# Feed-forward of a decoder layer: the activations turned by transposing DMAs, and the down projection two tiles behind

## What was changed

y and h are no longer turned by TensorE into PSUM and copied out by ACT. SyncE issues a transposing DMA from SBUF to SBUF for y (128x512), and two for h (halves of 128x1024), as soon as each is quantised. The quantised tiles and h_t have two buffers, and so has the PSUM bank of the down projection, which now runs two tiles behind, between chunks 1 and 2. Of quantising h, DVE keeps the low half and ACT takes the high half. The residual step of DVE is split into a scaling on ACT and an addition on POOL. The order on DVE changes: statistics and aggregate of tile i + 2 come earlier, its normalisation after chunk 2's product. Inner weight chunks 1 to 3 are issued after the first turn of y, and SyncE's program has no loop any more.

```diff
-            body(-1)
-            body(0)
-            body(1)
-            with engine.Fori(1, NT // 2 - 1) as j:
+            for i in range(-1, 4):
+                body(i)
+            with engine.Fori(2, NT // 2 - 2) as j:
                 body(2 * j, parity=0)
                 body(2 * j + 1, parity=1)
-            body(NT - 2)
-            body(NT - 1)
-            body(NT)
+            for i in range(NT - 4, NT + 2):
+                body(i)
...
+            def load_inner_weights(c):
                 for m, w in enumerate((gate_w, up_w)):
                     sp.dma_start(w[:, :, c * 512:(c + 1) * 512], pieces[:, :, c, m, :]).then_inc(inner_w_loaded[c], 16)
 
+            def turn_y(i, p):
+
+                if not first_use(i):
+                    sp.wait_ge(up_filled, 4 * i - 4)
+                sp.wait_ge(y_q_ready, i + 1)
+                sp.dma_start_transpose(y_t[p][:], y_q[p][:]).then_inc(y_t_loaded[p], 16)
+
+            def turn_h(i, p, ready, half, chunks, loaded):
+
+                if not first_use(i):
+                    sp.wait_ge(down_filled, i - 1)
+                sp.wait_ge(ready, i + 1)
+                sp.dma_start_transpose(h_t[p][:, chunks, :], h_q[p][:, half]).then_inc(loaded[p], 16)
...
+                p, before2, before, here, ahead, ahead2, ahead3 = stages(i, parity)
+                static = parity is None
+                if static and i == -1:
+                    load_inner_weights(0)
+                if here and ahead3:
+
+                    sp.wait_ge(y_ready, i + 1)
+                    sp.dma_start(x_in[1 - p][:], tile_rows(x2, i + 3)).then_inc(x_loaded[1 - p], 16)
+                if ahead:
+                    turn_y(i + 1, 1 - p)
+                if static and i == -1:
+                    for c in range(1, NC):
+                        load_inner_weights(c)
                     sp.dma_start(down_w[:], w_ternary[:, 2 * D:3 * D].rearrange("(c p) n -> p c n", p=128)
                                  ).then_inc(down_w_loaded, 16)
                 if before:
-                    sp.wait_ge(out_ready, i)
-                    sp.dma_start(tile_rows(out, i - 1), x_out[1 - p][:]).then_inc(out_stored[1 - p], 16)
-
-            whole_run(sp, body)
+                    turn_h(i - 1, 1 - p, low_q_ready, low, low_chunks, low_t_loaded)
+                    turn_h(i - 1, 1 - p, high_q_ready, high, high_chunks, high_t_loaded)
+                if before2:
+                    sp.wait_ge(out_ready, i - 1)
+                    sp.dma_start(tile_rows(out, i - 2), x_out[p][:]).then_inc(out_stored[p], 16)
+                if here:
+
+                    sp.dma_start(x_res[p][:], tile_rows(x2, i)).then_inc(res_loaded[p], 16)
+
+            for i in range(-1, NT + 2):
+                body(i)
...
+            def residual(i, p):
+
+                pool.wait_ge(res_loaded[p], load_count(i, p))
+                if not first_use(i):
+                    pool.wait_ge(out_stored[p], load_count(i, p) - 16)
+                pool.wait_ge(down_read, i + 1)
+                nc.gpsimd.tensor_tensor(x_out[p][:], down_out[p][:], x_res[p][:], ALU.add).then_inc(out_ready, 1)
+
...
+            def quantise_high(i, p):
+
+                act.wait_ge(h_rounded, 2 * i + 2)
+                if not first_use(i):
+                    act.wait_ge(high_t_loaded[p], load_count(i, p) - 16)
+                nc.scalar.activation(h_q[p][:, high], h_round[:, high], ACT.Identity, bias=unround_bias[:]
+                                     ).then_inc(high_q_ready, 1)
...
+            def scale_out(i, p):
+
+                act.wait_ge(down_filled, i + 1)
+                act.wait_ge(scale_down_ready, i + 1)
+                if not first_use(i):
+                    act.wait_ge(out_ready, i - 1)
+                nc.scalar.activation(down_out[p][:], down_psum[p][:], ACT.Identity, scale=scale_down[p][:]
+                                     ).then_inc(down_read, 1)
 
             def body(i, parity=None):
-                p, before, here, ahead, ahead2 = stages(i, parity)
+                p, before2, before, here, ahead, ahead2, ahead3 = stages(i, parity)
                 if here:
                     silu(i, p, 0)
                 if ahead:
                     round_y(i + 1)
                 if before:
-                    round_h(i - 1, 1 - p, 0)
-                    round_h(i - 1, 1 - p, 1)
+                    round_h(i - 1, 1 - p, low)
+                    round_h(i - 1, 1 - p, high)
+                    quantise_high(i - 1, 1 - p)
                 if here:
                     silu(i, p, 1)
+                if before2:
+                    scale_out(i - 2, p)
+                if here:
                     silu(i, p, 2)
-                if before:
-                    turn_h(i - 1, 0)
-                    turn_h(i - 1, 1)
-                if ahead:
-                    turn_y(i + 1, 1 - p)
-                if here:
                     silu(i, p, 3)
 
...
             def scales_h(i, p):
 
                 dve.wait_ge(h_step, 2 * i + 2)
+                if not (isinstance(i, int) and i == 0):
+                    dve.wait_ge(h_rounded, 2 * i)
                 nc.vector.reciprocal(scale_h[:], h_unit[:]).then_inc(scale_h_ready, 1)
-                nc.vector.tensor_tensor(scale_down[p][:], h_unit[:], w_mean[:, 2:3], ALU.mult)
-
-            def quantise_h(i, n):
-                dve.wait_ge(h_rounded, 2 * i + n + 1)
-                nc.vector.tensor_scalar(h_q[:, n * 1024:(n + 1) * 1024], h_round[:, n * 1024:(n + 1) * 1024],
-                                        ROUND, None, ALU.subtract).then_inc(h_q_ready, 1)
-
-            def residual(i, p):
-                dve.wait_ge(res_loaded[p], load_count(i, p))
-                if not (isinstance(i, int) and i < 2):
-                    dve.wait_ge(out_stored[p], load_count(i, p) - 16)
-                dve.wait_ge(down_filled, i + 1)
-                nc.vector.scalar_tensor_tensor(x_out[p][:], down_psum[:], scale_down[p][:], x_res[p][:], ALU.mult,
-                                               ALU.add).then_inc(out_ready, 1)
+                if not first_use(i):
+                    dve.wait_ge(down_read, i - 1)
+                nc.vector.tensor_tensor(scale_down[p][:], h_unit[:], w_mean[:, 2:3], ALU.mult
+                                        ).then_inc(scale_down_ready, 1)
+
+            def quantise_low(i, p):
+                dve.wait_ge(h_rounded, 2 * i + 1)
+                if not first_use(i):
+                    dve.wait_ge(low_t_loaded[p], load_count(i, p) - 16)
+                nc.vector.tensor_scalar(h_q[p][:, low], h_round[:, low], ROUND, None, ALU.subtract
+                                        ).then_inc(low_q_ready, 1)
 
             def body(i, parity=None):
-                p, before, here, ahead, ahead2 = stages(i, parity)
+                p, before2, before, here, ahead, ahead2, ahead3 = stages(i, parity)
                 if parity is None and i == -1:
                     largest_y(0)
-                    nc.vector.tensor_copy(identity_bf[:], identity[:]).then_inc(consts_ready, 1)
                     unit_y(0)
                     scales_y(0, 0)
                 if here:
                     inner(i, p, 0)
                 if ahead:
-                    quantise_y(i + 1)
+                    quantise_y(i + 1, 1 - p)
                 if here:
                     largest(i, p, 0)
                 if before:
-                    quantise_h(i - 1, 0)
-                    quantise_h(i - 1, 1)
+                    quantise_low(i - 1, 1 - p)
+                if ahead2:
+                    statistics(i + 2, p)
+                    dve.wait_ge(bn_step, i + 2)
                 if here:
                     inner(i, p, 1)
                 if ahead2:
-                    statistics(i + 2, p)
+                    aggregate(p)
                 if here:
                     largest(i, p, 1)
-                if ahead2:
-                    dve.wait_ge(bn_step, i + 2)
-                if here:
                     inner(i, p, 2)
-                if ahead2 and here:
-                    aggregate(p)
-                if here:
-                    largest(i, p, 2)
-                    inner(i, p, 3)
-                if ahead2 and not here:
-                    aggregate(p)
-                if here:
-                    largest(i, p, 3)
-
                 if ahead2:
                     normalise(i + 2, p)
                 if here:
-                    largest_h(i)
+                    largest(i, p, 2)
                 if ahead2:
                     largest_y(i + 2)
                 if here:
-                    unit_h(i)
+                    inner(i, p, 3)
                 if ahead2:
                     unit_y(i + 2)
                 if here:
-                    scales_h(i, p)
+                    largest(i, p, 3)
                 if ahead2:
                     scales_y(i + 2, p)
-                if before:
-                    residual(i - 1, 1 - p)
```

(153 more changed lines are left out.)

6 lines of the change are left out of this document (removed).

## What the kernel has to compute

```python
def _act_quant(x):
    scale = 127.0 / jnp.clip(jnp.max(jnp.abs(x), axis=-1, keepdims=True), 1e-05)
    return jnp.clip(jnp.round(x * scale), -128.0, 127.0) / scale

def _bitlinear(x, w):
    return jnp.einsum('bsi,oi->bso', _act_quant(x), _weight_quant(w))   # w: three levels

def _L0_ffn_ref(x, w_gate, w_up, w_down):          # 512 -> 2048 -> 512
    gate = jax.nn.silu(_bitlinear(x, w_gate))
    up = _bitlinear(x, w_up)
    return _bitlinear(gate * up, w_down)

x = x + _L0_ffn_ref(_layernorm(x), w_gate, w_up, w_down)
```

## Baseline

| | before |
|---|---|
| measured time, median of 3 runs | 1545.49 us (1544.51 to 1549.44) |
| span of the profiled execution | 1543.9 us |
| PE / DVE / ACT / POOL busy over the whole span | 91% / 68% / 51% / 43% |
| DVE product ff_h (L1676), 128x512 | 747 ns, x112 |
| DVE maximum ff_h_max (L1682), 128x512 | 680 ns, x112 |
| DVE maximum ff_y_max (L1649) | 686 ns, x28 |
| DVE normalise tile_y (L1643) | 546 ns, x27 |
| DVE quantise ff_h_q (L1701), 128x1024 | 693 ns, x56 |
| DVE residual ff_x_out (L1709) | 751 ns, x28 |
| ACT Silu (L1594), 128x512 | 688 ns, x112 |
| ACT round ff_h_round (L1585), 128x1024 | 1229 ns, x56 |
| ACT copies ff_h_t (L1603) / ff_y_t (L1599) | 1014 ns, x56 / 603 ns, x28 |

### Profiler output for the unedited kernel

The page is one execution under the profiler, slowest core; times in us unless marked ns, Lnnn a source line. Parts: engine busy times, 40 slices in busy tenths (PEclk is TensorE's granted clock), DMA queues, the critical chain, the costliest instruction groups (busy, mean ns, idle before and its releaser), DMA issues. The chain is left out here.

```text
span 1543.9 us, 29929 instructions
## 1 busy us (share of the span) xinstructions
PE 1412.4 (91%) x10322; PEld 1123.6 (73%) x10322; DVE 1045.2 (68%) x1986; ACT 785.3 (51%) x2035; POOL 671.0 (43%) x735
## 2 busy tenths in 40 slices
PE   5899999999999998858999999999999699999998
PEld 4788888888788886547989989899888255555553
DVE  5777777777777776336665556656664688898895
ACT  3555656665565566324333443333432476676764
POOL 3666666666666665225544555445542111111110
PEclk9999999999999999978999999999999899999999
DMA  6666666666666666275566555665552621211211
GB/s 200 158 158 157 156 149 155 155 155 156 155 155 155 155 150 163 85 203 140 173 190 205 158 156 179 194 193 153 166 171 64 221 74 61 76 67 61 82 61 42
DMA packets 110032, 220.32 MB, mean 143 GB/s; under 512 B 12496, under 2 KB 43712, under 8 KB 109984
## 3 DMA queue, kind: packets, MB, share of 16 engines
q1 hardware_dynamic: 109984, 219.70, 50.8%
HBM read 132.61 MB, written 28.31 MB: 104 GB/s over the span
## 5 line engine op out<-in xcount | busy, mean ns | idle before, releaser
L1059 POOL TENSOR_TENSOR ca_ctx_lo<-ca_ctx_raw,ca_ctx_hi 125x3072 fp32r<-125x3072 f32 x16 | 110.6, 6912 | 240.7 <-ACT ca_ctx_hi L1121 240.7
L349 ACT ACTIVATE sa_probs<-sa_scores,sa_neg_max 112x224 f32<-112x224 f32 x256 | 119.2, 466 | 161.5 <-DVE sa_neg_max L478 161.5
L282 POOL TENSOR_TENSOR sa_probs<-sa_probs,sa_rsums 112x896 f32<-112x896 f32 x64 | 114.3, 1787 | 96.1 <-DVE sa_rsums L483 96.1
L272 POOL TENSOR_TENSOR sa_swapped<-sa_swapped,sa_sin 128x448 f32<-128x448 f32 x64 | 75.6, 1182 | 153.2 <-DVE sa_swapped L466 153.1
L1316 PE MATMUL ca_bank<-ca_pt_hi,ca_ctx_hi 125*128 125x224 f32 x384 | 111.0, 289 | 30.3 <-DVE ca_pt_lo L1242 30.3
L487 DVE COPY sa_probs_t<-sa_turned 112x336 f32<-112x336 f32 x128 | 64.2, 502 | 104.3 <-PE sa_turned L668 104.3
L1594 ACT ACTIVATE ff_gate<-ff_gate_psum,ff_scale_gate 128x512 f32<-128x512 f32 x112 | 74.3, 688 | 102.4 <-PE ff_gate_psum L1791 94.9
L42 POOL TENSOR_TENSOR tile_tmp<-tile_mean_var,tile_newton 128x1 f32<-128x1 f32 x28 | 5.4, 192 | 271.0 <-DVE tile_mean_var L1638 260.5
L1791 PE MATMUL ff_gate_psum<-ff_gate_w,ff_y_t 128*128 128x512 bf16 x448 | 116.4, 383 | 4.4 <-DMA ff_up_w<-w_ternary 4.4
L1797 PE MATMUL ff_up_psum<-ff_up_w,ff_y_t 128*128 128x512 bf16 x448 | 115.9, 381 | 0.0
L1054 POOL TENSOR_TENSOR ca_ctx_t_lo<-ca_ctx_t_raw,ca_ctx_t_hi 128x3000 fp32r<-128x3000 f32 (+1 forms) x16 | 106.1, 6632 | 18.5 <-ACT ca_ctx_t_hi L1117 18.5
(11 more groups left out here) (181 smaller groups left out, 4467.4 us busy)
## 6 DMA issues: line engine op xcount, KB each, us to landing
sa_stacked<-sa_parts SPq DMA_DIRECT2D x512, 112.0 KB, 2.3
ca_ctx_t_raw<-in_context_t SPq DMA_DIRECT2D x16, 1500.0 KB, 14.4
ca_ctx_raw<-in_context SPq DMA_DIRECT2D x16, 1500.0 KB
sa_w_raw<-in_w_pieces SPq DMA_DIRECT2D x16, 768.0 KB, 5.2
ca_w_piece<-in_w_pieces SPq DMA_DIRECT2D x16, 768.0 KB, 10.2
x_in<-in_x SPq DMA_DIRECT2D x16, 448.0 KB, 3.9
sa_x_res<-in_x SPq DMA_DIRECT2D x16, 448.0 KB, 4.8
x<-sa_x_out SPq DMA_DIRECT2D x16, 448.0 KB, 5.8
```

Of the source, the lines that this page charges most:

```text
L272: nc.gpsimd.tensor_tensor(swapped[c % 2][:], swapped[c % 2][:], sin[:], ALU.mult).then_inc(rope_product, 1)
L282: nc.gpsimd.tensor_tensor(probs[gp][:, :, 0:2 * T], probs[gp][:, :, 0:2 * T], late, ALU.mult)
L349: nc.scalar.activation(probs[gp][:, h, 0:2 * T], scores[0:T, h, 0:2 * T], ACT.Exp, bias=neg_max[gp][:, G + h:G + h + 1], accum_out=sums[gp ...
L1059: nc.gpsimd.tensor_tensor(ctx_lo[:], ctx_raw[:], ctx_hi[:].bitcast(F32), ALU.subtract).then_inc(ctx_ready, 1)
```

## Timing with the edit

Change in run time: +1.7%.

The changed kernel takes 1574.38 us (median of 4 runs, 1573.53 to 1575.13), against 1547.01 us for the kernel before in the same runs: a ratio of 1.0174, 95% interval 1.0159 to 1.0189. It is slower by 27 us. The profiled execution has a span of 1572.6 us, 28.7 us more than before.

What follows compares the result with a forecast made beforehand. The prediction took a ring through ACT, DVE and POOL, 11.3 to 11.4 us a tile, as the bound: 3 us gained, 5 us lost at the start and 2 us at the end, net +4 to +5 us, so 1550 us, range 1522 to 1580.

Steps and rivals of the forecast that it cites:

- slower as the likeliest side: Whole kernel: chances 0.48 slower, 0.20 within 0.3%, 0.32 faster.
- 3 us gained in between: Feed-forward tiles between start and end: a period nearly the old one, 28 x 0.1 us, gives back 3 us.
- the sum: Links across ACT, DVE and POOL: 2.36 + 1.18 + 0.69 + 0.75 + 2.46 + 3.9 = 11.3 us a tile.
- the upper end of the range: Whole kernel: 1580 us; only DMAs under about 60 GB/s were named as making it much slower.
- TensorE was the limit: Feed-forward stage: 11.48 us a tile on TensorE, 1.12 us of it transposes; moving them leaves 10.36 us of matmuls.
- A ring of ACT, DVE and POOL: Feed-forward stage: dependent work from one scale of h to the next sets the period, 11.3 us, 11.4 with hand-overs.
- four large DVE operations: DVE, aggregate to normalisation, 2.46 us: four filled it before; now one maximum and one product, so about 1 us waiting.
- The normalisation takes 0.55 us: DVE, after the way through POOL: 0.55 us, within the about 3.9 us to the next scale of h.
- The start loses 5 us and the end 2 us: Stage ends: weights issued after the first y is quantised, 5 us; last tile's DMA, scaling and POOL addition, 2 us.
- the late weights: Stage start: pieces 1 to 3 of the inner weights are issued only once the first y is quantised.
- The DMAs have slack: Transposing DMAs, 640 KB a tile: some 8 us of slack each tile; under about 60 GB/s they would bind.

## Review

### Why the prediction was right in direction and short by 24 us

The forecast was 1550 us, in a range of 1522 to 1580, with slower as the likeliest side; measured were 1574.38 us. The main cause of the slowdown is that the normalisation on DVE runs beside the residual addition that the change gave to POOL. It goes from a mean of 546 to 1431 ns, and it lies in a ring of dependent work, a chain across ACT, DVE and POOL from one operation back to the same one of the next tile, that has taken over from TensorE. With one edit, POOL's addition made to wait for the normalisation, the kernel took 1549.87 us.

The direction was in part luck. The forecast had the slowdown come from the start and the end alone, 7 us, with 3 us gained in between; measured, the tiles in between lost 19.7 us. Nothing in the sum leads to the upper end of the range, in which the measured time lies. With the addition made to wait, the kernel was slower than the one before by only 0.13% (interval 0.03% to 0.22%).

- **TensorE was the limit, and removing the transposes takes it off.** Right. The 20 transposes cost 1.12 of 11.48 us a tile. With the ring opened in two places (the addition held back, and the aggregate moved ahead of the product of chunk 1), TensorE had no idle time in 238 us, at 10.36 us a tile, and the kernel took 1524.45 us.
- **A ring of ACT, DVE and POOL of 11.3 to 11.4 us binds instead.** Right, in its links and in its size without the collision. Two rounding passes, quantising the high half, the second Silu, the product, and the way from the aggregate through POOL to the normalisation were measured at 11.34 us a tile once the addition was held back. From tile 4 to 27 that kernel took 1510.63 - 1249.97 = 260.66 us, against 1505.60 - 1241.70 = 263.90 us before: the 3 us that were forecast as gained. That ACT's order matters by itself was shown too: with the second Silu ahead of quantising the high half the kernel took 1547.09 us, 27 us less than the changed kernel. One detail was wrong: the forecast has four large DVE operations fill the time from aggregate to normalisation before, and there were three.
- **The normalisation takes 0.55 us.** This is the step that failed. The sum took its duration from the profile before, where POOL ran only single-column operations and none beside it. The change has POOL start a 1.27 us addition when the reciprocal deviation is done, which is also what DVE waits for, so they collide in each tile from 4 to 27. The normalisation's 1.56 us instead of 0.55 made the ring 12.40 us. From tile 4 to 27 POOL's reciprocal deviations drift from 8.3 us behind those of before (1250.01 against 1241.70 us) to 28.0 us behind (1533.58 against 1505.60 us): 19.7 us lost in the steady state, where the forecast had 3 us gained. That explains 23 of the 24 us.
- **It was not the transposing DMAs that slowed DVE.** The kernel before, with its TensorE transposes and one POOL addition put behind the reciprocal deviation, showed a mean normalisation of 1211 ns and took 1555.75 us, 8 us more than without that addition.
- **The start loses 5 us and the end 2 us.** Right in sign and nearly in size. By tile 4 the profiled execution was 8.3 us behind, but 2.2 us of that were there before the stage began (the last reciprocal deviation of the part before it came at 1188.70 us, against 1186.45 us), so the start lost about 6 us; after tile 27 it lost 28.7 - 28.0 = 0.7 us more. The sum held only the late weights. Missed was that the turn of the second y is held up behind them and the down weights. Its y was quantised at 1215.83 us, but until 1220.25 us SyncE was still issuing the next input tile, which took it 5.70 us instead of the usual 0.4. The turn, issued at 1220.30 us, landed 8.0 us later instead of the usual 2.4. With the 2 MB of down weights issued behind it, the input tile was issued in 1.41 us, the turn landed in 5.4 us, and the kernel took 1566.56 us.
- **The DMAs have slack.** Right, except at the start. They landed in 2.4 us (y) and 2.8 us (each half of h), and carried the 10.36 us a tile of the opened ring as well.

The collision itself is shown; its mechanism inside the chip is read from a page. The Trainium skill, in "SBUF — State Buffer", section "SBUF: two separate sides", says that GpSimd and VectorE share one pair of SBUF ports, that it is "an exclusive lock, not a bandwidth split", that it is wanted by a VectorE operation in a 2-port mode or with two SBUF inputs, and that whoever starts first holds it for the whole instruction. The traces agree that one waits while the other runs on: POOL's addition kept the 1.27 us that it also took beside the maxima, the normalisation ended 0.28 us after it (1399.78 against 1399.50 us), and the maxima lost nothing. On who comes first they do not: the normalisation was the one delayed where the records have it start 0.01 us ahead of the addition (1398.22 against 1398.23 us), as well as where they have it start 0.09 us behind (1250.24 against 1250.15 us). No row names the mode in which the normalisation (one SBUF tensor in and one out) runs, so that this is the lock at work stays an inference.

The same section of the Trainium skill says that DMA and compute operations do not slow each other in SBUF, and the traces agree there as well: the normalisation took 547 ns with the transposing DMAs running and the addition held back.

For the start, the Trainium skill, in "DMA: Bandwidth & Descriptors", section "Two DMAs through the same engine are not ordered", says that descriptors of one queue on one DMA engine start in order. The trace agrees: the small turn, put behind a 2 MB load on the same queue, took 8.0 us to land, and 5.4 us with only inner weights and an input tile ahead of it.

### What to carry to other kernels

When work leaves the limiting engine, follow the next ring before counting the saving: write down the links from an operation back to itself in the next tile, across all engines, with the fixed order of each engine, and add them up. Then look at what the moved operations will run beside; here a POOL operation and a DVE operation released by the same event started together in each of 24 tiles, and the 0.55 us from a profile in which POOL was quiet did not hold, while the maxima's 0.68 us did. The mending can be one wait: an addition that nobody hurries for should wait until the operation that everybody waits for is through.

### What the runs showed of the hardware

- A POOL addition of 128x512 float32 beside DVE's normalisation (tensor_scalar, 128x512 float32, SBUF to SBUF) kept it from ending until 0.28 us after the addition's end: 0.55 became 1.56 us. The addition kept its 1.27 us, though in most tiles DVE's operation had started up to 0.02 us earlier in the records. Beside a tensor_reduce of the same size neither was slowed.
- A transposing DMA from SBUF to SBUF held SyncE's queue for 1.19 us (128x512 bf16) and 1.3 us (128x1024 bf16, two in 2.61 us), where a plain 256 KB DMA held it for 0.35 to 0.46 us, and landed in 2.4 and 2.8 us.
